# Attention in a one-core vision block: projections and turns spread over two heads of four, value product in nine rounds

### What does this kernel compute?

```python
q_content = heads(q_c @ W_qdec, HEAD_DIM)
k_rope = heads(x @ W_krope, ROPE_DIM)
q_rope = heads(q_c @ W_qrope, ROPE_DIM)
...
q_rope = _apply_rope(q_rope, cos, sin)
k_rope = _apply_rope(k_rope, cos, sin)
q = jnp.concatenate([q_content, q_rope], axis=-1)
k = jnp.concatenate([k_content, k_rope], axis=-1)
scores = jnp.einsum('bhqd,bhkd->bhqk', q, k) * scale
scores = jnp.where(causal[None, None], scores, jnp.float32(-jnp.inf))
attn = jax.nn.softmax(scores, axis=-1)
out = jnp.einsum('bhqk,bhkd->bhqd', attn, v)
```

### What does the change do?

The lists of events are rewritten: the eight projections for the next four heads lie four each in the first and second head, where two lay in the first and six in the second; of the four turns of a pair three stay in the even head and the last query turn (B1) goes to the odd head, ahead of O0. The value product no longer walks the key tiles with all column tiles of a half at once. Each of the four column tiles has a list of nine products of its own, (half, query tile, key tile), from both halves, and every round takes the next one of each list. A round waits for the latest exponential and causal mask that any of its four products needs. The second half of the output comes out in reversed tile order, so the division writes it in two instructions, the second one backwards.

```diff
--- before.py
+++ after.py
@@ -377,9 +377,13 @@
 NC, NS = len(CH), len(ST)
 DIAGONAL = [u for u in range(NS) if ST[u][1] >= 4 * ST[u][0]]
 ND = len(DIAGONAL)
-VALUES = ((0, 4), (4, 6), (6, 9), (9, NS))
+
+TURNS = [[(0, i, kt) for kt in range(i + 1)] + [(1, 3 - i, kt) for kt in range(8 - i)] for i in range(4)]
+ROUNDS = len(TURNS[0])
+NEEDS = [max(ST.index((c, kt, max(0, kt - 4 * c) * P)) for c, i, kt in (TURNS[w][r] for w in range(4))) for r in range(ROUNDS)]
+VALUES = ((0, 3), (3, 5), (5, 8), (8, ROUNDS))
 NV = len(VALUES)
-GROUP_OF = [v for v, (lo, hi) in enumerate(VALUES) for u in range(lo, hi)]
+GROUP_OF = [next(v for v, (lo, hi) in enumerate(VALUES) if lo <= min(u, ROUNDS - 1) < hi) for u in range(NS)]
 NH = B * HEADS
 NP = NH // 2
 
@@ -390,10 +394,10 @@
 
 
 ORDERS = (
-    "Y2 M1 O0 A0 a0 Y3 Y4 Y5 B0 V0 b0 Y6 Y7 Y8 M0 P0 V1 A1 a1 Y9 Y10 Y11 B1 V2 b1 P1 V3 N0 N1",
-    "Y2 M1 P2 O0 Y3 Y4 Y5 P3 V0 Y6 Y7 Y8 M0 P4 V1 P5 Y9 Y10 Y11 P6 V2 P7 V3 N0 N1",
-    "Y2 M1 O0 A0 a0 Y3 Y4 Y5 B0 V0 b0 Y6 Y7 Y8 M0 V1 A1 a1 Y9 Y10 Y11 B1 V2 b1 V3 N0 N1",
-    "Y2 M1 O0 Y3 Y4 Y5 V0 Y6 Y7 Y8 M0 V1 Y9 Y10 Y11 V2 V3 N0 N1",
+    "Y2 M1 O0 P0 Y3 Y4 Y5 P1 V0 A0 a0 Y6 Y7 Y8 M0 P2 V1 B0 b0 Y9 Y10 Y11 P3 V2 A1 V3 a1 N0 N1",
+    "Y2 M1 B1 O0 b1 Y3 Y4 Y5 P4 V0 P5 Y6 Y7 Y8 M0 P6 V1 Y9 Y10 Y11 P7 V2 V3 N0 N1",
+    "Y2 M1 O0 Y3 Y4 Y5 V0 A0 a0 Y6 Y7 Y8 M0 V1 B0 b0 Y9 Y10 Y11 V2 A1 V3 a1 N0 N1",
+    "Y2 M1 B1 O0 b1 Y3 Y4 Y5 V0 Y6 Y7 Y8 M0 V1 Y9 Y10 Y11 V2 V3 N0 N1",
 )
 
 
@@ -623,14 +627,13 @@
                     n, j = h // J, h % J
                     if v == 0 and h > 0:
                         pe.wait_ge(att_ready, h)
-                    for u in range(*VALUES[v]):
-                        c, kt, lo = ST[u]
-                        pe.wait_ge(exp_done, h * NS + u + 1)
-                        if u in DIAGONAL:
-                            pe.wait_ge(causal, h * ND + DIAGONAL.index(u) + 1)
-                        for i in range(lo // P, 4):
-                            last = pe.matmul(acc[32 * i:32 * i + 32, c * P:(c + 1) * P], vst[:, n % 2, kt, j, :],
-                                             prob[:, u, i * P:(i + 1) * P], start=(kt == 0), stop=(kt == 4 * c + i))
+                    for r in range(*VALUES[v]):
+                        pe.wait_ge(exp_done, h * NS + NEEDS[r] + 1)
+                        pe.wait_ge(causal, h * ND + sum(u <= NEEDS[r] for u in DIAGONAL))
+                        for w in range(4):
+                            c, i, kt = TURNS[w][r]
+                            last = pe.matmul(acc[32 * w:32 * w + 32, c * P:(c + 1) * P], vst[:, n % 2, kt, j, :],
+                                             prob[:, c * 4 + kt, i * P:(i + 1) * P], start=(kt == 0), stop=(kt == 4 * c + i))
                     last.then_inc(av_done, 1)
 
                 def turn_output(h):
@@ -850,9 +853,11 @@
                         dve.wait_ge(att_ready, h)
                     dve.reciprocal(rcp[:], o[:, :, CON]).then_inc(rcp_ready, 1)
                     dve.wait_ge(rcp_ready, h + 1)
-                    dst = att[:, b * BT:(b + 1) * BT, (g * J + j) * CON:(g * J + j + 1) * CON]
-                    dve.tensor_tensor(dst, o[:, :, 0:CON], rcp[:].rearrange("p (t a) -> p t a", a=1).to_broadcast([P, BT, CON]),
-                                      ALU.mult).then_inc(att_ready, 1)
+                    cols = slice((g * J + j) * CON, (g * J + j + 1) * CON)
+                    over = rcp[:].rearrange("p (t a) -> p t a", a=1)
+                    dve.tensor_tensor(att[:, b * BT:b * BT + 4, cols], o[:, 0:4, 0:CON], over[:, 0:4].to_broadcast([P, 4, CON]), ALU.mult)
+                    dve.tensor_tensor(att[:, b * BT + 4:(b + 1) * BT, cols][:, ::-1], o[:, 4:8, 0:CON],
+                                      over[:, 4:8].to_broadcast([P, 4, CON]), ALU.mult).then_inc(att_ready, 1)
 
                 for t in range(BT):
                     arrange(dve, arr_step, t, 0, t, first_arr)
```

### What did one profiled run look like?

One profiled execution on the slowest core, in us unless ns is written; L12 is line 12 of the kernel. 1 busy time (PEld: TensorE's weight loads), 2 busy tenths in 40 slices (PEclk: granted clock), 3 DMA queues, 4 the chain that ended last, 5 costly groups with the idle time before them and its releaser, 6 DMA issues. The chain is left out here.

```text
span 923.1 us, 20571 instructions
## 1 busy us (share of the span) xinstructions
PE 849.0 (92%) x7558; PEld 693.8 (75%) x7558; DVE 551.8 (60%) x1507; ACT 397.4 (43%) x886; POOL 254.0 (28%) x581
## 2 busy tenths in 40 slices
PE   5477899999999999999999999986979999999998
PEld 3356678777787777787777877774868888888887
DVE  0836556657657657566576577557674455545554
ACT  2132355545555555555455555444413233323332
POOL 1200055263281461552632811124101011011000
PEclk9587599999999999999999999997989999999999
DMA  8000000000000000000000000020020020020002
GB/s 254 8 0 1 1 2 1 2 1 2 2 2 2 1 2 2 2 1 2 2 2 2 1 2 2 2 83 1 1 69 1 1 69 1 0 68 0 0 0 91
DMA packets 16326, 15.87 MB, mean 17 GB/s; under 512 B 5488, under 2 KB 12912, under 8 KB 16240
## 3 DMA queue, kind: packets, MB, share of 16 engines
q1 hardware_dynamic: 16240, 14.69, 5.1%
HBM read 12.59 MB, written 2.10 MB: 16 GB/s over the span
## 5 line engine op out<-in xcount | busy, mean ns | idle before, releaser
L726 ACT ACTIVATE prob<-sc 128x512 f32<-128x512 f32 (+3 forms) x384 | 175.9, 490 | 138.8 <-PE sc L594 126.4
L803 DVE CUSTOM_DVE_ANT_0 mxp<-mxp,mask_qk 128x512 f32<-128x512 f32 (+3 forms) x256 | 121.3, 514 | 54.7 <-PE mxp L573 54.4
L569 PE MATMUL mxp<-khi,qhi 48*128 48x512 f32 (+3 forms) x384 | 146.8, 382 | 3.1 <-DVE qlo L791 1.5
L590 PE MATMUL sc<-qhi,khi 50*128 50x512 f32 (+3 forms) x384 | 145.2, 378 | 1.9 <-DVE qhi L834 1.7
L759 POOL TENSOR_SCALAR_AFFINE_SELECT prob<-prob 128x128 f32<-128x128 f32 x256 | 70.3, 292 | 267.8 <-ACT prob L726 265.7
L573 PE MATMUL mxp<-khi,qlo 48*128 48x512 f32 (+3 forms) x384 | 134.2, 350 | 0.0
L571 PE MATMUL mxp<-klo,qhi 48*128 48x512 f32 (+3 forms) x384 | 134.2, 349 | 0.0
L592 PE MATMUL sc<-qlo,khi 48*128 48x512 f32 (+3 forms) x384 | 132.8, 346 | 0.0
L594 PE MATMUL sc<-qhi,klo 48*128 48x512 f32 (+3 forms) x384 | 132.4, 345 | 0.0
L1219 DVE TENSOR_TENSOR hm<-sg,pc 128x512 f32<-128x512 f32 x64 | 43.8, 688 | 117.4 <-ACT sg L1141 117.4
L1141 ACT ACTIVATE sg<-pc 128x512 f32<-128x512 f32 x64 | 38.1, 598 | 167.1 <-PE pc L70 167.1
(11 more groups left out here) (194 smaller groups left out, 1843.1 us busy)
## 6 DMA issues: line engine op xcount, KB each, us to landing
gu<-in_guT SPq DMA_DIRECT2D x8, 512.0 KB, 5.0
xT<-in_xT SPq DMA_DIRECT2D x4, 512.0 KB, 7.2
xin<-in_x SPq DMA_DIRECT2D x4, 512.0 KB, 10.0
dn<-in_dnT SPq DMA_DIRECT2D x8, 256.0 KB, 5.1
out_h<-h SPq DMA_DIRECT2D x4, 512.0 KB, 2.9
wkr<-in_W_krope SPq DMA_DIRECT2D x1, 512.0 KB, 5.2
wqx<-in_W_qrope SPq DMA_DIRECT2D x1, 256.0 KB, 5.5
wo<-in_W_o SPq DMA_DIRECT2D x1, 256.0 KB, 3.7
```

The source lines that it names most:

```text
L569: pe.matmul(out, qhi[own, r, q], khi[own, r, keys], start=True, stop=False)
L590: pe.matmul(out, khi[more, r, key], qhi[more, r, q], start=True, stop=False)
L726: act.activation(prob[:, u, lo:W], sc[u % BANKS][:, lo:W], ACT.Exp, scale=SCALE).then_inc(exp_done, 1)
L803: dve.tensor_tensor_reduce(out=chunk, in0=chunk, in1=mask_qk[:, W - w:W], scale=1.0, scalar=LOWEST, op0=ALU.add, op1=ALU.max, accum_out=ro ...
```

### What were the times without the change?

| | before |
|---|---|
| median of 3 runs | 923.62 us (920.15 to 923.8) |
| the profiled execution: its own time, its span | 924.84 us, 923.1 us |
| TensorE matmuls busy | 849.0 us (92%) |
| VectorE busy | 551.8 us (60%) |
| ScalarE busy | 397.4 us (43%) |
| GpSimd busy | 254.0 us (28%) |
| value matmuls (L632), 2304 instructions | 106.6 us busy |
| share of full TensorE clock granted, whole span | 0.956 |

### What happened to the run time?

New time over old: 1.0128, so slower.

The changed kernel takes 934.48 us (median of 4 runs, 933.6 to 936.45); the kernel before takes 923.71 us beside it. The ratio is 1.0128, 95% interval 1.0099 to 1.0158: slower by about 11 us. The profiled execution took 933.6 us, its span is 931.9 us.

What follows compares the result with a forecast made beforehand. The prediction took TensorE, almost never idle in attention, to bound the kernel: 923.6 us, less 28 for the shorter value product and projection waits, plus 21 for new waits, gives 917 us, range 906 to 927.

Steps and rivals of the forecast that it cites:

- The step that saw this: Odd heads, Y4: TensorE waits for the low half of B1, 0.8 to 1.1 us in 15 heads, 12 to 17 us.
- nine full rounds save 21 us: Value product: nine full rounds instead of twelve steps save 0.66 us a head, 21 us over 32 heads.
- 4 us of waits for exponentials: Third and fourth heads: V0's third round waits for the exponential of Y5, 0.3 us in 16 heads, 4 us.
- 0 to 5 us for masks and turns: Causal masks queued behind a projection's turns on GpSimd, and turns behind fresh projections, cost 0 to 5 us.
- The price of a round: Value product: each step costs 0.22 us however many column tiles it fills.
- waits for prep: Projections on TensorE: the second no longer follows a turn closely, so most of the 7.1 us of waits goes.
- The likeliest case: Whole kernel: faster by over 0.5%, chance 0.57, with 917 us predicted.
- The way to slower: B1's low half 1.8 us too late, mask waits 0.3 us every head: losses 41 us, about 936 us; slower 0.09.

### Why was the prediction wrong?

The forecast was 917 us, faster by 7 us; measured were 934.5 us, slower by 11 us.

**Main cause.** The last query turn of the next pair (B1) was moved from the even heads to the start of the odd ones, with only two short events between it and the products (Y4) that need its low half. In 15 heads TensorE stands still there, 18 us in total, and after four of these waits in the profiled execution it ran at half clock, 1.2 GHz, for 3 to 4 us. With that turn back in the even heads, and the nine rounds kept, the kernel took 910.6 us, by the ratios to the kernel before 26 us less than the change. The new lists of events without the rounds took 935.0 us: the loss is theirs. Putting the turn back moved other turns and projections too; that it was this turn is told by the waits, as the one at Y4 is the only large one that went.

**The step that saw this was right in kind and too small.** The prediction let TensorE wait at Y4 for the low half of B1, 0.8 to 1.1 us a head and 12 to 17 us in all. Measured: the turn starts at 317.30, VectorE's low half ends at 319.55, 2.25 us later, the upper end of what was expected, because the copy of the row maxima, the reciprocal and the two halves of the division all run ahead of it. What was left out is the 0.25 us from that end to the first product. Y4 started 1.75 us after Y3 (the score product ahead of it) instead of 0.39, 1.36 us lost in seven second heads; in the fourth heads and the last second head 0.37 us had been lost there before (Y4 0.76 us after Y3), so 0.99 us is new: 7 x 1.36 + 8 x 0.99 = 17 us. In the third heads, where no turn stands ahead of Y3 any more, Y4 started 0.63 us after it instead of 0.39, 2 us in seven heads, which the prediction did not have.

**A term was missing: the clock.** The prediction counted idle time at its length. In the changed kernel the four heads with half clock were together 5.6 us longer than others of their kind. With the wait filled with redundant products, and otherwise unchanged, the kernel took 929.7 us instead of 934.5 (by ratios 6.5 us less, of which some 2 us are an earlier Y4), and past the first head no stretch of the attention was left at half clock. The Trainium skill, page "TensorE: Matmul & The Clock Gate", section "What's actually happening", says that the clock has two levels and is granted by how busy TensorE has been; the trace agrees on the levels, with 0.50 and 1.00 of full clock and mixed values only in stretches that hold a change, and the filled wait, after which no fall came, fits the rest.

**The step that failed most: "nine full rounds save 21 us".** The prediction priced a round of four products as it does a step of the old product, and took nine instead of twelve as 0.66 us saved in each of 32 heads; against this it set 4 us of waits for exponentials and 0 to 5 us for masks and turns. Of the 14 to 15 us that this leaves, 4 came, and no other step of the sum was off by as much. The price of a round was right: a step costs about 0.22 us however many of the four column tiles it fills, and where nothing holds it up, V0 (the first block of the value product) went from 1.01 us (four steps) to 0.83 us (three rounds). The Trainium skill, page "TensorE: Matmul & The Clock Gate", section "The mechanism", has matmuls start and end in program order; no run here tests whether that is why a partly filled step costs as much as a full one. But the waits took back most of the 0.66 us a head. Counted from the start of each block to the next instruction, four heads had 12.65 us of value product before (without the waits for prep behind it) and 12.05 us after, at full clock: 4 to 5 us over 32 heads. A round waits for the latest of four products from different key tiles, so it needs later exponentials and masks than the old steps did at the same place:

- In the third and fourth heads V0 stands right behind Y5, whose exponential its third round needs, and takes 1.11 us instead of 0.83; the prediction had this one, at 4 us. Moving one round from V0 to the next block was worth 0.6%, 5.5 us, in the kernel with the turn moved back; 1.4 us of it were waits for masks in the second heads.
- In the fourth heads V2 and V3 together take 1.33 us, where four rounds without a wait are about 1.03 (0.16 and 4 x 0.22), against 1.45 before: of 0.43 us hoped for, 0.12 came. The masks of the last three key tiles run on GpSimd from 493.72 to 494.53 us, V2 and V3 from 493.70 on.
- Behind projections the masks wait until GpSimd has arranged the projected tile. The prediction put this, with waits for fresh projections, at 0 to 5 us. In the kernel with the rounds and the old lists, six projections in a second head, it alone was 8.7 us, and that kernel took 921.3 us, 4 us less than before by its ratio. Spreading the projections, as the change does, cuts it to 2.6 us.

**What came as said.** The waits for prep (the PSUM tile of turns and projections), 7.1 us, went; by the lengths of the heads about 8 us were won.

The sum from the traces: value product -4, waits for prep -8, Y4 +17 and in the third heads +2, half clock +6, together +13 us. In the profiled executions the attention, from its first score product to its last, took 13.2 us more. The whole span grew by only 8.8 us, because the stretch ahead of the attention, whose work the change leaves as it was, was 4.7 us shorter at a higher granted clock; why is open. Before and after (stretch, its length, TensorE busy, count, granted clock, DMA):

```profile
0.00:106.31 106.31, 68.59 (x297) 0.73 0.20 57
106.31:600.60 494.29, 479.02 (x5537) 1.00 0.01 2
...
0.00:101.60 101.60, 63.65 (x298) 0.77 0.21 60
101.60:609.10 507.50, 478.50 (x5540) 0.98 0.01 2
```

The likeliest case failed because the gain was counted with too few waits and the loss without the clock. The way to slower that the prediction named, a later low half and mask waits, was the right place; it had given slower a chance of 0.09. That its 936 us lie near the measured 934.5 is luck: it had 27 us at Y4 and 10 us at the masks, where 17 and 3 were measured, and the gain of the rounds in full and no clock.

### What carries over to other kernels?

When a transfer between engines is moved closer to its use, add up the whole serial chain of the slowest engine behind it, with the hop to the next engine, and compare it with the work that is left in between; here four other VectorE instructions stood in the chain. When work is packed into fuller steps, a step inherits the latest of its inputs, so move the steps later or the producers earlier along with it: the rounds alone gave 0.4%, with the turns well placed and one round deferred the kernel gained 2.2%. An idle gap on TensorE may cost more than its length.

### What did the runs show of the hardware that was not expected?

A single idle gap of 1.2 us in a stream that keeps TensorE over 90% busy was followed by half clock in 4 of 15 cases in one execution of the changed kernel, and the kernel with the new lists alone had four such falls too, after gaps of 1.1 to 1.2 us. In the stretch from 416 to 420 us of the changed kernel TensorE was busy 2.69 of 4 us, in the next four microseconds the granted clock was 0.57. The length of the gap alone does not decide it. The gap of 1.0 us that the kernel before had in each of its first heads but the last was followed by none, and neither were the seven gaps of 1.24 us in the kernel with the rounds and the old lists. Ahead of those seven TensorE had run projections and a round of the value product (203.66 to 204.08 us), ahead of the gap at Y4 ten turns, from 316.84 to 318.12 us, and the short Y3. Whether that is the reason was not tested, and what tells the four from the other eleven gaps stays open. Redundant products that kept TensorE busy through the wait made the kernel 0.7% faster.
